# Gated attention and expert routing: the tanh factor moves into the copy of P, expert numbers move to PSUM, the ranks add one-hot rows by matmul, GpSimd takes sign and epsilon of the norms

**Trace summary.** The page is one execution under the profiler, slowest core; times in us unless marked ns, Lnnn a source line. Parts: engine busy times, 40 slices in busy tenths (PEclk is TensorE's granted clock), DMA queues, the critical chain, the costliest instruction groups (busy, mean ns, idle before and its releaser), DMA issues.

```text
span 318.0 us, 6507 instructions
## 1 busy us (share of the span) xinstructions
PE 275.2 (87%) x1680; PEld 223.3 (70%) x1681; DVE 190.8 (60%) x534; ACT 107.9 (34%) x262; POOL 156.5 (49%) x157
## 2 busy tenths in 40 slices
PE   2999998989898989898889998899999988999500
PEld 1348995969696969695667766688888776888300
DVE  1038376888888888896667576565555455546300
ACT  1035576656565656542323101212121222212000
POOL 3034564568686767652305382134433545555650
PEclk9999899999999999997999999999999999999855
DMA  6999900729484946069845799686797789898790
GB/s 198 337 340 389 325 34 14 265 101 314 151 275 184 297 161 232 34 235 331 268 132 112 190 269 320 143 137 125 148 184 106 131 161 182 168 188 133 101 114 11
DMA packets 30469, 59.96 MB, mean 189 GB/s; under 512 B 4912, under 2 KB 4912, under 8 KB 30256
## 3 DMA queue, kind: packets, MB, share of 16 engines
q0 software_dynamic: 8304, 20.06, 32.4%
q1 hardware_dynamic: 16384, 27.30, 26.1%
q10 hardware_dynamic: 5760, 12.34, 12.8%
HBM read 34.65 MB, written 28.45 MB: 198 GB/s over the span
## 4 chain that ended last, share of the span: by engine, by line
PE 60%; DMA 12%; DVE 11%; issue 5%; DVEq 3%; POOL 2%; ACTq 2%; ACT 2%; SPq 0%; POOLq 0%
PE gb L1192 8%; PE gb L1193 7%; PE gb L1194 7%; PE tp L1184 7%; DMA out_rows<-y_sb,add_at 6%; PE sc L1311 5%; PE mb L1254 4%; PE sc L1300 4%; PE sc L1192 3%; PE sc L1194 3%; PE sc L1193 3%; PE gb L1201 3%; DMA rows_dram<-h_sb 3%; PE sc L1201 2%; POOL out_rows L1143 2%
## 5 line engine op out<-in xcount | busy, mean ns | idle before, releaser
L1143 POOL DMA_INDIRECT out_rows<-y_sb,add_at x39 | 60.9, 1562 | 70.5 <-ACT add_at L554 27.7
L547 ACT CAST xT_hi<-tp 128x512 fp32r<-128x512 f32 x39 | 22.9, 587 | 92.8 <-PE tp L1184 73.9
L1056 POOL TENSOR_TENSOR we_lo<-we_raw,we_hi 128x512 fp32r<-128x512 f32 x32 | 41.3, 1304 | 7.7 <-ACT we_hi L444 7.1
L1192 PE MATMUL gb<-aT_hi,m_hi 128*128 128x256 f32 x128 | 38.2, 298 | 0.3 <-ACT gT L471 0.3
L1192 PE MATMUL gb<-we_hi,xT_hi 128*128 x84 | 35.5, 422 | 3.2 <-DVE xT_lo L969 2.1
L1113 POOL DMA_INDIRECT rows_dram<-h_sb,place x32 | 33.3, 1040 | 8.9 <-issue 6.6
L1194 PE MATMUL gb<-aT_hi,m_lo 128*128 128x256 f32 x128 | 36.7, 287 | 0.0
L1061 POOL TENSOR_TENSOR rstd<-ve,half_neg 128x2 f32<-128x2 f32 x16 | 13.8, 861 | 46.5 <-DVE ve L642 25.1
L1193 PE MATMUL gb<-aT_lo,m_hi 128*128 128x256 f32 x128 | 36.6, 286 | 0.0
L1193 PE MATMUL gb<-we_lo,xT_hi 128*128 x84 | 33.2, 396 | 0.0
L969 DVE TENSOR_TENSOR xT_lo<-tp,xT_hi 128x512 fp32r<-128x512 f32 x39 | 26.7, 685 | 10.8 <-ACT xT_hi L547 10.8
(11 more groups left out here) (182 smaller groups left out, 545.9 us busy)
## 6 DMA issues: line engine op xcount, KB each, us to landing
rows<-rows_dram ACTq DMA_DIRECT2D x35, 256.5 KB, 3.4
we_raw<-in_L_ffn_W_e SPq DMA_DIRECT2D x8, 1024.0 KB, 8.8
x_sb<-in_x SPq DMA_DIRECT2D x8, 512.0 KB, 6.9
c_sb<-in_ctx SPq DMA_DIRECT2D x8, 512.0 KB, 5.5
out_rows<-x_sb SPq DMA_DIRECT2D x8, 512.0 KB
rows_dram<-in_x SPq DMA_DIRECT2D x1, 2048.0 KB, 17.3
be_sb<-in_L_ffn_b_e ACTq DMA_DIRECT2D x1, 2048.0 KB, 7.1
out_rows<-in_x POOLq DMA_DIRECT2D x4, 320.0 KB, 7.5
```

The source lines that it names most:

```text
L547: nc.scalar.copy(xT_hi[:, u % XU], tbv[u % XU]).then_inc(xT_hi_done, 1)
L1056: nc.gpsimd.tensor_tensor(we_lo[:, ds(n, 1), :], we_raw[:, ds(n, 1), :], we_hi[:, ds(n, 1), :].bitcast(fp32), ALU.subtract).then_inc(w_lo_ ...
L1143: pool.indirect_dma_start(out=into, out_offset=bass.IndirectOffsetOnAxis(ap=add_at[:, b % AU:b % AU + 1], axis=0), in_=y_sb[:, b % AU, :], ...
L1192: nc.tensor.matmul(dst, k_hi(k), rhs_hi(k), start=(k == 0), stop=False)
```

**Old kernel.**

| what | value |
|---|---|
| time, median of 3 runs | 315.98 us (315.36 to 317.36) |
| profiled execution, its own time | 319.87 us |
| span of the profile | 318.0 us, 6507 instructions |
| granted TensorE clock, mean | 0.961 |
| busy over the span: PE, DVE, ACT, POOL | 275.2, 190.8, 107.9, 156.5 us |
| one turn in the middle, 70.48 to 86.53 us | 16.05 us long; PE 14.60, DVE 13.70, ACT 9.58, POOL 11.76 us busy |
| PE in the turn from 86.60 us: transposes of a_sb, transposes of c_sb, ranks | start at 95.91, 96.83, 98.86 us |

**Task.**

```python
def _L0_xattn_ref(text, features, Wq, bq, Wk, bk):
    Q = jnp.einsum('btx,dx->btd', text, Wq) + bq
    K = jnp.einsum('bpx,dx->bpd', features, Wk) + bk
    scores = jnp.einsum('btd,bpd->btp', Q, K) * scale          # scale = 512 ** -0.5
    attn = jax.nn.softmax(scores, axis=-1)
    return jnp.einsum('btp,bpd->btd', attn, features)

def _L0_ffn_ref(x, W_gate, b_gate, W_e, b_e):
    logits = x @ W_gate + b_gate
    _, top_idx = jax.lax.top_k(logits, 2)
    y_all = jax.nn.relu(jnp.einsum('bsd,edh->bseh', x, W_e) + b_e)
    y = jnp.take_along_axis(y_all, top_idx[..., None], axis=2)
    return y.mean(axis=2)

x = x + jnp.tanh(g_xattn[0]) * _L0_xattn_ref(_layernorm(x), ctx_4096, Wq, bq, Wk, bk)
x = x + jnp.tanh(g_ffn[0]) * _L0_ffn_ref(_layernorm(x), W_gate, b_gate, W_e, b_e)
```

**Change tried.** Four things are changed. The tanh of the attention gate, which VectorE multiplied into the inverse softmax sums (att_gain), is multiplied into P as ScalarE copies its transpose out of PSUM. The row of expert numbers against which the best two are compared lies in PSUM for the first five groups (it stays in SBUF for the last three). VectorE no longer adds the two one-hot rows to a mask: TensorE adds them, with two matmuls where there was one, and the sum that the running total needs is made by one reduction (newly) behind the reading of the ranks. And GpSimd adds the epsilon to the variance (both norms) and negates the mean (first norm), which VectorE did.

```diff
--- before.py
+++ after.py
@@ -41,7 +41,7 @@
 SCALE = float(D) ** -0.5
 FAR = -3e38
 EPS = 1e-5
-MS = 7
+MS = 6
 YB_EARLY = [0, 1, 0, 2, 1, 0, 2, 3]
 YB_AFTER = {2: 0, 4: 1, 5: 2, 6: 3, 8: 5, 9: 4, 10: 6, 11: 7}
 AU = 2 * BU
@@ -170,7 +170,6 @@
         exp_shift = sb_in(s1, "exp_shift", [P, TJ], fp32)
         exp_sum = sb_in(s1, "exp_sum", [P, TJ], fp32)
         exp_inv = sb_in(s1, "exp_inv", [P, TJ], fp32)
-        att_gain = sb_in(s1, "att_gain", [P, TJ], fp32)
         st1 = sb_in(s1, "st1", [P, TJ, 6], fp32)
         mv1 = sb_in(s1, "mv1", [P, TJ, 2], fp32)
         neg_mean1 = sb_in(s1, "neg_mean1", [P, TJ], fp32)
@@ -184,7 +183,7 @@
         logit = sb_in(s1, "logit", [P, TJ, E], fp32)
         best = sb_in(s1, "best", [P, TJ, E], fp32)
         best_at = sb_in(s1, "best_at", [P, TJ, E], u32)
-        mask = sb_in(s1, "mask", [P, TJ, E], bf16)
+        newly = sb_in(s1, "newly", [P, E], bf16)
         s1.close()
         s2 = ExitStack()
         y_sb = sb_in(s2, "y_sb", [P, AU, D], fp32)
@@ -206,6 +205,7 @@
         l_ps = mb[:, 32:32 + TJ * E].rearrange("p (j e) -> p j e", e=E)
         rk_ps = mb[:, 64:64 + TJ * E].rearrange("p (j e) -> p j e", e=E)
         cum_ps = mb[:, 128:128 + GROUPS * E]
+        iota_ps = mb[:, 448:448 + E]
         list_ps = [t[0:1, 256:256 + 4 * LB].rearrange("p (q b) -> p q b", q=4) for t in (mb, tp[1])]
         tb = [tp[2], tp[0]]
         yb = [gb[0], gb[1], sc[0], sc[1]]
@@ -258,6 +258,8 @@
 
         st1_step = sem("st1_step")
         rstd1_done = sem("rstd1_done")
+        ve1_done = sem("ve1_done")
+        ve2_done = sem("ve2_done")
         a_ready = sem("a_ready")
         aT_done = sem("aT_done")
         aT_hi_done = sem("aT_hi_done")
@@ -274,7 +276,6 @@
         shift_done = sem("shift_done")
         exp_done = sem("exp_done")
         inv_done = sem("inv_done")
-        att_gain_done = sem("att_gain_done")
         pt_done = sem("pt_done")
         pt_evac = sem("pt_evac")
         pv_done = sem("pv_done")
@@ -448,7 +449,7 @@
 
             def norm1(g):
 
-                act.wait_ge(rstd1_done, 2 * g + 2)
+                act.wait_ge(rstd1_done, 3 * g + 3)
                 if not (isinstance(g, int) and g == 0):
                     act.wait_ge(row_summed, TJ * g)
                 for j in range(TJ):
@@ -477,6 +478,7 @@
                 piece_hi(0, k)
             norm1(1)
             act.wait_ge(vec_evac, 1)
+            act.wait_ge(tanh_done, 1)
 
             def evac_c(g, j):
                 act.wait_ge(cT_done, TJ * g + j + 1)
@@ -486,7 +488,8 @@
 
                 for j in range(TJ):
                     act.wait_ge(pt_done, TJ * g + j + 1)
-                    nc.scalar.copy(p_sb[:, j], sc[j][:, P:2 * P]).then_inc(pt_evac, 1)
+                    nc.scalar.activation(p_sb[:, j], sc[j][:, P:2 * P], ACT.Identity,
+                                         scale=tanh_g[:, 0:1]).then_inc(pt_evac, 1)
 
             def exps(g):
                 act.wait_ge(shift_done, g + 1)
@@ -637,9 +640,6 @@
 
                 for j in range(TJ):
                     nc.vector.bn_aggr(mv1[:, j], st1[:, j]).then_inc(st1_step, 1)
-                dve.wait_ge(st1_step, 5 * q + 4)
-                nc.vector.tensor_scalar(neg_mean1[:, :], mv1[:, :, 0], -1.0, None, ALU.mult)
-                nc.vector.tensor_scalar(ve1[:, :], mv1[:, :, 1], EPS, None, ALU.add).then_inc(st1_step, 1)
 
             def stats1(q, g):
                 for j in range(TJ):
@@ -701,6 +701,8 @@
             nc.vector.tensor_copy(bb[:, :], bb_ps)
             nc.vector.tensor_copy(w_vec[:, :], w_ps).then_inc(vec_evac, 1)
             nc.vector.memset(h_sb[:, :, :, USED:ROW], 0.0).then_inc(tail_filled, 1)
+            dve.wait_ge(const_done, CONSTS)
+            nc.vector.tensor_copy(iota_ps, iota_e[:, :])
             dve.wait_ge(vec_evac, 1)
             dve.wait_ge(a_ready, TJ)
             row_products(0)
@@ -740,29 +742,28 @@
                     nc.vector.max_index(best_at[:, j], best[:, j], logit[:, j]).then_inc(mask_step, 1)
 
             def masks_hot(g):
+                numbers = iota_ps if g < AHEAD else iota_e
                 dve.wait_ge(mask_step, MS * g + 5)
-                nc.vector.tensor_tensor(chosen[:, :, :, :], iota_e[:, None, None, :].to_broadcast([P, TJ, TOPK, E]),
+                nc.vector.tensor_tensor(chosen[:, :, :, :], numbers[:, None, None, :].to_broadcast([P, TJ, TOPK, E]),
                                         best_at[:, :, 0:TOPK, None].to_broadcast([P, TJ, TOPK, E]),
-                                        ALU.is_equal).then_inc(mask_step, 1)
-
-            def masks_sum(g):
-                dve.wait_ge(mask_step, MS * g + 6)
-                nc.vector.tensor_tensor(mask[:, :, :], chosen[:, :, 0], chosen[:, :, 1], ALU.add).then_inc(mask_ready, 1)
+                                        ALU.is_equal).then_inc(mask_ready, 1)
 
             def masks(g):
                 masks_logit(g)
                 masks_max(g)
                 masks_index(g)
                 masks_hot(g)
-                masks_sum(g)
 
             def taken_first(g):
 
-                nc.vector.tensor_tensor(taken[:, :], taken[:, :], mask[:, 0], ALU.add).then_inc(mask_step, 1)
+                dve.wait_ge(mask_ready, g + 1)
+                with nc.allow_low_precision(reason="a whole number of at most four"):
+                    nc.vector.tensor_reduce(newly[:, :], chosen[:, :, :, :].rearrange("p j c e -> p e (j c)"),
+                                            AX.X, ALU.add).then_inc(mask_step, 1)
 
             def taken_second(g):
-                dve.wait_ge(mask_step, MS * g + 7)
-                nc.vector.tensor_tensor(taken[:, :], taken[:, :], mask[:, 1], ALU.add).then_inc(mask_step, 1)
+                dve.wait_ge(mask_step, MS * g + 6)
+                nc.vector.tensor_tensor(taken[:, :], taken[:, :], newly[:, :], ALU.add).then_inc(mask_step, 1)
 
             def taken_more(g):
                 taken_first(g)
@@ -885,11 +886,6 @@
                 nc.vector.tensor_tensor(early[:, 0:E], early_end[:, :], early_first[:, :],
                                         ALU.subtract).then_inc(route_step, 1)
 
-            def att_gains(g):
-                dve.wait_ge(inv_done, g + 1)
-                nc.vector.tensor_scalar(att_gain[:, :], exp_inv[:, :], tanh_g[:, 0:1], None,
-                                        ALU.mult).then_inc(att_gain_done, 1)
-
             def inverses(g):
                 dve.wait_ge(exp_done, TJ * g + TJ)
                 nc.vector.reciprocal(exp_inv[:, :], exp_sum[:, :]).then_inc(inv_done, 1)
@@ -897,9 +893,9 @@
             def x1_tile(g, j):
 
                 if j == 0:
-                    dve.wait_ge(att_gain_done, g + 1)
+                    dve.wait_ge(inv_done, g + 1)
                 dve.wait_ge(pv_done, TJ * g + j + 1)
-                nc.vector.scalar_tensor_tensor(x_sb[:, ds(g % XR, 1), j], sc[j][:, :], att_gain[:, j:j + 1],
+                nc.vector.scalar_tensor_tensor(x_sb[:, ds(g % XR, 1), j], sc[j][:, :], exp_inv[:, j:j + 1],
                                                x_sb[:, ds(g % XR, 1), j], ALU.mult, ALU.add).then_inc(x1_ready, 1)
 
             def stats2_tiles(g):
@@ -915,8 +911,6 @@
                 dve.drain()
                 for j in range(TJ):
                     nc.vector.bn_aggr(mv2[:, j], st2[:, j]).then_inc(st2_step, 1)
-                dve.wait_ge(st2_step, 5 * g + 4)
-                nc.vector.tensor_scalar(ve2[:, :], mv2[:, :, 1], EPS, None, ALU.add).then_inc(st2_step, 1)
 
             def group(g, first, ahead):
                 soft(g)
@@ -937,12 +931,10 @@
                 inverses(g)
                 if not first:
                     masks_logit(g - 1)
-                att_gains(g)
                 if not first:
                     masks_max(g - 1)
                     masks_index(g - 1)
                     masks_hot(g - 1)
-                    masks_sum(g - 1)
                 if g == AHEAD + 1:
                     orders(0)
                 if ahead:
@@ -1056,14 +1047,17 @@
                 nc.gpsimd.tensor_tensor(we_lo[:, ds(n, 1), :], we_raw[:, ds(n, 1), :],
                                         we_hi[:, ds(n, 1), :].bitcast(fp32), ALU.subtract).then_inc(w_lo_done, 1)
 
-            def rstd(q, steps, var_eps, rstd_, done):
-                pool.wait_ge(steps, 5 * q + 5)
-                nc.gpsimd.tensor_tensor(rstd_[:, :], var_eps[:, :], half_neg[:, :], ALU.pow).then_inc(done, 1)
+            def rstd(q, steps, mv, ve, ve_done, rstd_, done):
+                pool.wait_ge(steps, 4 * q + 4)
+                nc.gpsimd.tensor_scalar(ve[:, :], mv[:, :, 1], EPS, None, ALU.add).then_inc(ve_done, 1)
+                pool.wait_ge(ve_done, q + 1)
+                nc.gpsimd.tensor_tensor(rstd_[:, :], ve[:, :], half_neg[:, :], ALU.pow).then_inc(done, 1)
 
             def rstd1_of(q):
 
-                rstd(q, st1_step, ve1, rstd1, rstd1_done)
-                pool.wait_ge(rstd1_done, 2 * q + 1)
```

(13 more changed lines are left out.)

**After the run.** Slower: a run takes 1.5% more time than it did.

The changed kernel took 322.5 us (median of 4 runs, 320.98 to 323.99) against 316.67 us for the kernel before on the same chip: a ratio of 1.0146, 95% interval 1.0092 to 1.0200. It is slower by about 1.5%. The profiled execution took 323.16 us, with a span of 321.4 us and a mean granted TensorE clock of 0.930, where the kernel before had 0.961.

The account below looks back on a forecast made before the run. TensorE, busiest in the attention turns, was held by its mask wait, with VectorE's work ahead on the path. A turn gains 0.6 to 1.1 us, about 0.8, so 4 us in five turns: 311.8 us, range 309.0 to 315.5.

Parts of the forecast that it names:

- the masks: TensorE's wait at the ranks in attention turns, 1.4 us at most: masks come 1.7 us earlier, so TensorE should no longer stop there.
- two more small matmuls: On TensorE in the attention turns: the added matmuls cost under 0.1 us.
- the size of that gain: In each attention turn, x1 tiles come only about 1 us earlier, as aT_lo follows the mask; next scores wait for them.
- the price of the norm on GpSimd: Norm loop to a_sb: two more GpSimd operations of about 0.2 us, less 0.19 us, and one for the second norm; some 0.3 us a turn.
- hardly any slack: Norm loop: a_sb follows GpSimd's power and shift at once, and TensorE transposes it with hardly any slack; no size given.
- the way to the other side: GpSimd's small operations take about 0.9 us more, lengthening each turn by some 0.4 us: 318 us; slower by over 1% had chance 0.11.

**Why the prediction was wrong.**

**The outcome and its cause.** Faster by 1.3% was forecast (311.8 us, where 315.98 us had been measured before), and the kernel became slower by 1.5%. The main cause is the small operations of the norm on GpSimd, which stand on the way to a_sb, the normalised rows that TensorE transposes next: TensorE came to wait there, and its granted clock fell behind that wait, in turns of 16.7 to 17.0 us where they had been 16.0 us. With those operations alone put back on VectorE the kernel took 0.986 (0.980 to 0.992) of the time of the kernel before, against 1.0146 (1.0092 to 1.0200) with the whole change; with them left on GpSimd, but taken ahead of one weight piece (GpSimd's splitting of a part of an expert's weights, 1.3 us), 0.980 (0.972 to 0.988). In the traces of both the turns took 14.7 us.

**Right: the masks.** The prediction held that TensorE waits 1.4 us in a turn for the masks, and that without att_gain, with the comparison at 0.2 us and without the sum of the one-hot rows they come early enough. So it was: the comparison took 0.19 us, and with the norm left on VectorE the turns shrank from 16.0 to 14.7 us, TensorE being busy for 14.5 us of them. The prediction counted two more small matmuls; there are three, at 0.03 us each in the chain of waits, and that still is under its 0.1 us.

**Too low: the size of that gain.** The prediction cut the gain to about 1 us, as the low halves and the x1 tiles (the rows behind the attention, which VectorE writes) were thought to come only that much earlier and to hold up the next scores. The measured 1.3 us is nearly all of the wait: with the norm left on VectorE the second x1 tile of a turn came 5.5 us behind the start of a_sb, where it had been 6.75 us.

**Wrong: the price of the norm on GpSimd.** This is the step that failed. It was priced at some 0.3 us in a turn: three operations of 0.2 us, less a former wait of 0.19 us (0.2 to 0.4 us, as one of the three belongs to the second norm). It cost 2.2 us, the turn of 16.9 us less one of 14.7 us, and of that 1.0 us is a longer path and some 1.2 us the clock, for which the sum had no term. First the path: from the start of the second x1 tile to the start of a_sb it grew from 9.28 us (85.48 to 94.76) to 10.31 us (70.56 to 80.87), so by 1.0 us. Most of this is size: the addition of epsilon held the chain for 0.65 us behind a weight piece and not for 0.2 us, and the negation for 0.25 us. VectorE's product with the same a_sb rows ran beside the piece, for 2.19 us instead of 0.68 us, and it ended 0.6 us after the piece had. Each engine's operation took longer beside the other than elsewhere (the addition took 0.22 us at 58.05 us); that they held each other up is read from these times and not tested by itself. On this reading the change moved the collision and did not end it: before, it was the negated mean that took 1.13 us on VectorE beside such a piece. By the Trainium skill (SBUF — State Buffer, "Who interferes with whom") a VectorE instruction with two SBUF inputs contends with a GpSimd instruction that reads SBUF, the contention is an exclusive lock, and the order of issue decides who blocks. The trace agrees that one is held for about the length of the other, as the product took 1.5 us longer beside a piece of 1.3 us (76.97 to 78.27 us); but by the profile the product that was held began first, at 76.64 us.

**Missed: what a wait costs in that place.** The prediction said that a_sb comes with hardly any slack, and stopped there. The wait itself is small, 2.3 us in four turns. But in the turn traced, TensorE had done the router's matmuls of 8 columns (16 in the profile) and two transposes before, then stood for 0.46 us, and the granted clock went from 1.00 to 0.50 until some 3.4 us later; twelve transposes took 2.82 us where they had taken 1.5 us. They lie on the path to the next x1 tile, so the turn paid for it. With the wait filled by matmuls of no use the clock stayed at 1.00 and the turns fell from 16.9 to 15.7 us, although the filling made 0.9 us of work itself; the path from the x1 tile to a_sb stayed at 10.3 us. So the turn of 16.9 us is 14.7 us of the three good parts, 1.0 us of longer path and some 1.2 us of clock. And 15.7 us is less than the 16.0 us of before: with the longer path alone a turn would still have gained, and the fall of the clock made the loss of it. By the Trainium skill (TensorE: Matmul & The Clock Gate, "What's actually happening") the activity monitor sets the clock to one of two levels, half and full; the trace agrees, as its stretches show 0.50 and 1.00 and, where it turns, a mean of the two.

**Half seen: the way to the other side.** The prediction's strongest way to a slower kernel named the right place, GpSimd's small operations beside a busy VectorE, with 0.4 us more in a turn and 318 us. Its sum does not come out: 0.9 us more, against a gain of 0.8 us, makes a loss of 0.1 us. Nor does the power show 0.9 us of delay: it took 0.72 us elsewhere in the same trace (88.25 us) and 1.09 us there. The place was right; the turn grew by 0.83 us (16.03 to 16.87 on average over four turns), because the clock was not in the sum.

**Where the rest lies.** At the second x1 tile of the last full turn the changed kernel was 4.8 us late, 1.8 us of which arose before the first turn, and 3.4 us at the end; the expert blocks gave 1.4 us back, as TensorE waited less in them. This follows the two traced executions; the medians lie 5.8 us apart. Why the start lost 1.8 us was not tried. In the traces VectorE's first product with a_sb starts 0.84 us later there (31.88 against 31.04 us, as TensorE's work ahead of it ended later) and takes 1.48 us beside GpSimd's weight pieces, where it had taken 0.73 us. The loss is there with the norm back on VectorE too (first x1 tile at 54.45 us, before at 52.6 us), so it is not the norm's alone.

**What stays open.** Why the clock fell behind this wait is not shown; that filling the wait keeps it up is. With the norm part alone in the kernel before, the ratio was 1.002 (0.997 to 1.006), so that a loss from it without the other three parts is not shown. On a third chip one execution of the changed kernel took 318.08 us at a mean clock of 0.954, and another 321.77 us at 0.930, the kernel before 319.14 to 320.27 us. So the size of the loss in the whole time is not settled; it may vary with how often the clock falls, but the faster execution was not traced.

**What to carry to other kernels.**

When a change removes TensorE's longest wait in a loop, look for the next chain that closes the loop, and add up its slack and every operation that the change puts on it, in the order in which its engine takes them: here 1 us more on GpSimd, with the fall of the clock behind it, turned a gain of 1.3 us in a turn into a loss of 0.83 us. Before moving small operations to an engine that also does long ones, see whether they can stand ahead of a long one; that order alone brought the turns from 16.9 to 14.7 us here. And when TensorE's busy time rises with the same work, read the granted clock of the stretch first.

**What the runs showed of the hardware that was not expected.**

A wait of 1.43 us ahead of the ranks, behind twelve transposes, left the clock at 1.00 in the kernel before in all of the middle turns; a wait of 0.46 us ahead of the transposes, behind the router's matmuls of 8 columns and two transposes, was followed by a fall to 0.50 in the changed kernel. So the length of a wait alone doesn't tell what it costs here. The two differ in what TensorE did before; that this decides is not shown.

The stretches around the longer wait in the kernel before (stretch, length, busy us of PE, PEld, DVE, ACT, POOL with counts, then granted clock, DMA share, GB/s):

```profile
97.00:98.00 1.00, 0.43 (x4) 0.19 (x2) 0.78 (x8) 1.00 (x4) 0.86 (x2) 1.00 0.95 367
98.00:99.00 1.00, 0.14 (x6) 0.15 (x7) 0.97 (x3) 0.57 (x2) 0.46 (x1) 1.00 0.43 164
99.00:100.00 1.00, 1.00 (x10) 0.48 (x8) 1.00 (x4) 0.00 (x0) 0.00 (x0) 1.00 0.01 4
```

TensorE is busy for 0.57 us of two, and the clock is granted in full before, in and behind it.
